# One P*V step per head group, behind its last mask, and a new written order of all engines' steps in an attention + MoE layer

## The chip, the cores and the metric

The kernel runs on one core of a Trainium2 chip. The metric is the device time of one execution in microseconds (us); the figure for a kernel is the median of its runs. Engines: PE is TensorE (PEld its weight loads), DVE is VectorE, ACT is ScalarE, POOL is GpSimd, SP is SyncE, which here only issues DMAs.

## What is computed

One layer with post-norm: x = layernorm(x + attention(x)), then x = layernorm(x + moe(x)), for x of 2 x 512 x 256 in float32.

```python
q, k, v = (x @ W.T, split into 16 heads of 16)        # S = 512, B = 2
scores = where(causal, -inf, q k^T / sqrt(16)); attn = softmax(scores)
out = (attn v) @ Wp.T
# moe: 8 experts of width 96, the two best by softmax(x @ router_w.T), weights normalised
h = silu(x gate_w^T) * (x up_w^T);  y = sum over experts of coeff * (h down_w^T)
```

## The kernel before

**One order for all engines.** PLAN_TEXT (line 59) is a written list of steps, each a word such as PV.2.1: a name, a group (or batch, or chunk) and a part. Every engine's program walks the same list and issues the instructions of the steps that are its own, so the list sets the order within each engine's queue. Between engines a step waits on semaphores counted from the list (`after`). A step that waits holds up everything behind it on its engine.

**Attention.** The 16 heads of each of 2 batches make 8 groups of 4 heads (g = 0 to 7). PJ (PE, line 711) projects q and k, PH (ACT, 429) and PL (DVE, 554) split them into a high and a low part, and FI (POOL, 301) issues the DMAs that fill the stacks of heads; VP (PE, 724) and VC (ACT, 434) make v. For each group: S1 (PE, 742 and the mask matmuls 753) computes scores in 5 units with queries on the partitions, and MX (DVE, 567) takes their row maxima. NM (PE, 759), NH (ACT, 441), NL (DVE, 573) and the SP steps NE and ND (321) put the negated maxima into the stack by DMA. S2 (PE, 774) computes the scores again, transposed and with the maximum subtracted, in 5 units; EX (ACT, 449 and 452) exponentiates them into pt, which has two buffers used by turns. PM (POOL, 367) zeroes one diagonal block of pt above the diagonal; there are 4 a group, the last of which waits for the last EX (MASK_NEEDS = 1, 3, 3, 4). PV (PE, 790) multiplies pt by v, with a row of ones for the sums, into one PSUM bank; there are 4 steps a group, with 512, 384, 128 and 256 columns (PV_ORDER), each of 4 heads, and step u waits for PM u alone. OC (ACT, 459) copies the bank out and waits for the last PV; PV of the next group waits for OC. OT (PE, 799) transposes back, ON (DVE, 581 and 584) divides by the sums. The score units are three PSUM tiles of two banks shared by S1 and S2; UNIT_TEXT says which step uses which, and a step waits for the MX or EX that read the unit last. Two single banks, 6 and 7, serve all small outputs in turn; PV uses 6 from its first step to its last. EX of group g waits for PV of group g - 2, since pt has two buffers.

**Around it.** OTR, OA, Y, YA (805, 466, 815, 590) make the output projection and the sum with x; YT, RS, LN (527 to 537, POOL 360) normalise; XT, XH, XL (823, 469, 599) transpose and split the result. RL, LC, RT, RK, TH, RW, RC, RD (832, 474, 839, 604 to 617, 477, 622 to 630, 846, 634) choose the experts; RK is a chain of small DVE instructions. LG (POOL, 410) issues loads of the gate and up weights, GH (ACT, 485) and GL (POOL, 375) split them; GL waits in its first step for the last fills, whose source it overwrites. WH and WL (490, 379) split the down weights. GG and GP (PE, 864) are the gate and up products, 12 chunks each of 2 halves; SG and GA (499, 501, 637), GM (647), CB (PE, 875), HM (655), HH (ACT, 511) and HL (POOL 383 or DVE 659) make the hidden values. The up product has one bank, so GP of chunk g + 1 waits for GM of chunk g; the coefficients have one bank, so CB waits for HM of the chunk before. DN (PE, 894) is the down product, YR (882) the residual, YS, RZ, LZ the last norm, OU (SP, 326) the stores. KO (POOL, 389 to 402) makes constants for the experts; OA and RL need them. ZS (POOL, 387) presets stacks.

The lines that the change touches on PE are these:

```python
elif step == "PV":
    j = PV_ORDER[u]
    after(pe, "PM", g, u)
    ...
    for h in range(QH):
        last = nc.tensor.matmul(pv_bank[32 * h:32 * h + VW, j * P:S], ...,
                                start=(u == 0), stop=(u == NT - 1), skip_group_check=True)
    last.then_inc(done["PV"], 1)
```

Of the kernel before, what the change touches and what calls it, by code (L numbers as in the profile page):

```python
# [64 lines left out]
NL.0.0 PL.1.3 VP.1.0 ND.0.0 MX.1.2 VP.1.1 S1.1.4 VC.1.0 MX.1.3 S1.2.0 VP.1.2 MX.1.4 FI.3.0 S2.0.0
VP.1.3 FI.3.1 EX.0.0 MX.2.0 FI.3.2 NM.1.0 S2.0.1 NH.1.0 S1.2.1 VC.1.1 NE.1.0 NL.1.0 S2.0.2 MX.2.1
EX.0.1 LG.0.0 ND.1.0 LG.0.1 EX.0.2 S1.2.2 PM.0.0 S2.0.3 MX.2.2 LG.0.2 PV.0.0 EX.0.3 LG.0.3 S1.2.3
PM.0.1 S2.0.4 MX.2.3 S1.2.4 FI.4.0 EX.0.4 PV.0.1 FI.4.1 FI.4.2 MX.2.4 GH.0.0 S2.1.0 GH.0.1 S1.3.0
PM.0.2 EX.1.0 PM.0.3 MX.3.0 PV.0.2 NM.2.0 S2.1.1 GH.0.2 PV.0.3 NH.2.0 EX.1.1 S1.3.1 NE.2.0 NL.2.0
S2.1.2 MX.3.1 OC.0.0 PM.1.0 S1.3.2 ND.2.0 EX.1.2 OT.0.0 MX.3.2 S2.1.3 PV.1.0 GH.0.3 EX.1.3 ON.0.0  # L70
S1.3.3 S2.1.4 GH.0.4 PM.1.1 MX.3.3 S1.3.4 GH.0.5 FI.5.0 EX.1.4 PV.1.1 FI.5.1 MX.3.4 S2.2.0 FI.5.2
GH.0.6 S1.4.0 EX.2.0 PM.1.2 MX.4.0 NM.3.0 S2.2.1 PM.1.3 NH.3.0 PV.1.2 EX.2.1 S1.4.1 NE.3.0 GL.0.0
NL.3.0 PV.1.3 MX.4.1 GL.0.1 GH.0.7 S2.2.2 ND.3.0 OC.1.0 S1.4.2 PM.2.0 EX.2.2 S2.2.3 MX.4.2 GL.0.2
OT.1.0 PV.2.0 GL.0.3 EX.2.3 ON.1.0 GL.0.4 S1.4.3 GH.0.8 S2.2.4 PM.2.1 GH.0.9 MX.4.3 S1.4.4 GH.0.10
PM.2.2 EX.2.4 PV.2.1 GL.0.5 MX.4.4 PV.2.2 GH.0.11 S2.3.0 PM.2.3 S1.5.0 EX.3.0 GL.0.6 NM.4.0 PV.2.3
MX.5.0 GL.0.7 S2.3.1 NH.4.0 OC.2.0 NE.4.0 S1.5.1 GL.0.8 NL.4.0 EX.3.1 S2.3.2 MX.5.1 OT.2.0 GL.0.9
ND.4.0 EX.3.2 S1.5.2 PM.3.0 ON.2.0 S2.3.3 GL.0.10 PV.3.0 EX.3.3 MX.5.2 GL.0.11 S1.5.3 PM.3.1 S2.3.4
MX.5.3 S1.5.4 EX.3.4 PM.3.2 PV.3.1 MX.5.4 PM.3.3 PV.3.2 S2.4.0 S1.6.0 EX.4.0 NM.5.0 PV.3.3 MX.6.0
NH.5.0 S2.4.1 OC.3.0 NE.5.0 S1.6.1 NL.5.0 EX.4.1 S2.4.2 MX.6.1 OT.3.0 ND.5.0 EX.4.2 PM.4.0 S1.6.2
ON.3.0 S2.4.3 PV.4.0 EX.4.3 MX.6.2 OTR.0.0 PM.4.1 S1.6.3 OA.0.0 PM.4.2 S2.4.4 MX.6.3 OTR.0.1 EX.4.4  # L80
PV.4.1 OA.0.1 PV.4.2 PM.4.3 S1.6.4 Y.0.0 MX.6.4 Y.0.1 PV.4.3 YA.0.0 S2.5.0 OC.4.0 S1.7.0 YT.0.0
EX.5.0 Y.0.2 MX.7.0 RS.0.0 Y.0.3 S2.5.1 YA.0.1 S1.7.1 EX.5.1 LN.0.0 NM.6.0 NH.6.0 PM.5.0 S2.5.2
NE.6.0 YT.0.1 EX.5.2 PV.5.0 S2.5.3 NL.6.0 RS.0.1 MX.7.1 ND.6.0 OT.4.0 EX.5.3 LN.0.1 S1.7.2 PM.5.1
S2.5.4 PM.5.2 PV.5.1 ON.4.0 WH.0.0 WH.0.1 WL.0.0 PV.5.2 MX.7.2 WH.0.2 XT.0.0 WL.0.1 WH.0.3 XH.0.0
WL.0.2 S1.7.3 WH.0.4 XL.0.0 WH.0.5 WL.0.3 MX.7.3 XT.0.1 EX.5.4 WL.0.4 XH.0.1 S1.7.4 WL.0.5 S2.6.0
XL.0.1 PM.5.3 EX.6.0 MX.7.4 RL.0.0 PV.5.3 LC.0.0 S2.6.1 OC.5.0 RT.0.0 S2.6.2 EX.6.1 RK.0.0 GG.0.0
GG.0.1 EX.6.2 PM.6.0 S2.6.3 SG.0.0 PV.6.0 TH.0.0 GA.0.0 EX.6.3 NM.7.0 S2.6.4 RW.0.0 GP.0.0 NH.7.0
PM.6.1 EX.6.4 GP.0.1 NE.7.0 NL.7.0 PM.6.2 PV.6.1 GM.0.0 PM.6.3 ND.7.0 RC.0.0 PV.6.2 RD.0.0 PV.6.3
GG.1.0 OC.6.0 OT.5.0 GG.1.1 ON.5.0 S2.7.0 SG.1.0 OT.6.0 EX.7.0 GA.1.0 S2.7.1 GP.1.0 ON.6.0 EX.7.1
S2.7.2 GP.1.1 EX.7.2 PM.7.0 S2.7.3 GM.1.0 CB.0.0 PV.7.0 EX.7.3 HM.0.0 S2.7.4 HH.0.0 PM.7.1 CB.1.0  # L90
GG.2.0 HM.1.0 EX.7.4 PM.7.2 PV.7.1 HL.0.0 HH.1.0 PV.7.2 GG.2.1 GP.2.0 PM.7.3 SG.2.0 GP.2.1 HL.1.0
GA.2.0 PV.7.3 GM.2.0 GG.3.0 OC.7.0 CB.2.0 GG.3.1 HM.2.0 GP.3.0 SG.3.0 OT.7.0 HH.2.0 GA.3.0 GP.3.1
HL.2.0 ON.7.0 GG.4.0 GM.3.0 OTR.1.0 OTR.1.1 OA.1.0 GG.4.1 OA.1.1 CB.3.0 SG.4.0 Y.1.2 HM.3.0 Y.1.3
GA.4.0 HH.3.0 HL.3.0 Y.1.0 YA.1.1 Y.1.1 YT.1.1 GP.4.0 YA.1.0 RS.1.1 GP.4.1 YT.1.0 GG.5.0 GG.5.1
# [12 lines left out]

# [33 lines left out]

# [791 lines left out]
```

## Time and profile before

| | us |
|---|---|
| median of 3 runs | 187.46 (186.38, 187.46, 188.54) |
| the profiled execution, own time | 186.22 |
| its span, first to last instruction | 184.4 |
| PE busy | 166.2 (90%) |
| DVE busy | 119.4 (65%) |
| ACT busy | 80.7 (44%) |
| POOL busy | 78.1 (42%) |
| mean granted clock of TensorE | 0.985 |

Busy time is time in which an engine has an instruction in work; the sum of idle time of the PE is 18 us. What the profiled execution has beyond its span, 1.8 us, lies before the first and behind the last instruction. In the stage tables a granted clock of 1.00 is 2.4 GHz and 0.50 is 1.2 GHz.

### The profile page before, as it was taken

Reading aid. Unit: us, or ns where it says so; the run is one execution under the profiler, and the core shown is the slowest. Engines: PE = TensorE matmul, PEld = TensorE weight load, DVE = VectorE, ACT = ScalarE, POOL = GpSimd, SP = SyncE. Lnnn points to the kernel's source line nnn. Section 1 sums busy time; section 2 is a strip of 40 time slices with the busy share of each in tenths; the row PEclk is TensorE's granted clock in tenths of the full one; section 3 lists DMA queues with packets and bytes.
Section 4 is the critical chain, followed back from the end, with each engine's and each line's share of the span. In section 5 each row is a group of like instructions: output and inputs, shape, how many; then the busy total and the mean of one; then the engine's idle time right before and its main releaser. Section 6 shows DMA issues by size and latency. Waiting matters only on the chain.

```text
span 184.4 us, 3149 instructions
## 1 busy us (share of the span) xinstructions
PE 166.2 (90%) x1187; PEld 105.6 (57%) x1187; DVE 119.4 (65%) x246; ACT 80.7 (44%) x124; POOL 78.1 (42%) x121
## 2 busy tenths in 40 slices
...
GB/s 100 383 372 283 362 41 3 150 211 317 18 327 21 0 11 0 4 4 0 4 0 4 4 0 4 0 0 0 2 4 0 0 0 47 71 0 0 0 0 114
DMA packets 4765, 13.17 MB, mean 71 GB/s; under 512 B 784, under 2 KB 1040, under 8 KB 4752
## 3 DMA queue, kind: packets, MB, share of 16 engines
...
q8 instruction: 9, 0.15, 0.3%
q14 instruction: 4, 0.03, 0.1%
...
## 4 chain that ended last, share of the span: by engine, by line
PE 73%; DMA 6%; POOL 6%; DVE 5%; issue 4%; ACT 4%; DVEq 0%; ACTq 0%; POOLq 0%
PE unit L864 17%; PE unit L894 9%; PE bank L790 8%; PE unit L774 5%; PE unit L742 4%; PE bank L724 4%; PE bank L815 4%; PE bank L711 4%; PE unit L711 3%; DMA early<-xT_dram 3%; DMA stack<-qk 3%; PE bank L875 3%; POOL pt L367 2%; PE bank L864 2%; PE unit L753 2%
## 5 line engine op out<-in xcount | busy, mean ns | idle before, releaser
L567 DVE TENSOR_REDUCE mx<-unit 128x2 f32<-128x1024 f32 (+3 forms) x56 | 48.7, 913 | 13.1 <-PE unit L753 12.9
L449 ACT ACTIVATE pt<-unit 128x1024 f32<-128x1024 f32 x32 | 32.2, 1025 | 8.9 <-PE unit L774 8.6
L864 PE MATMUL unit<-stack,qk 128*128 128x512 f32 x126 | 34.8, 409 | 0.5 <-DVE early L647 0.5
L367 POOL TENSOR_SCALAR_AFFINE_SELECT pt<-pt 128x512 f32<-128x512 f32 x32 | 20.6, 674 | 29.1 <-ACT pt L449 26.6
L790 PE MATMUL bank<-pt,vv 128*32 128x512 f32 (+3 forms) x256 | 23.1, 449 | 4.8 <-POOL pt L367 4.8
L864 PEld LDWEIGHTS unit<-stack,qk 128*128 128x128 f32 x126 | 22.1, 188 | 7.5 <-issue 2.7
L360 POOL TENSOR_TENSOR rstd<-var_eps,minus_half 128x2 f32<-128x2 f32 x8 | 5.7, 717 | 36.5 <-DVE var_eps L532 36.5
L774 PE MATMUL unit<-stack 64*128 64x512 f32 (+3 forms) x128 | 20.0, 371 | 0.4 <-ACT pt L449 0.4
L742 PE MATMUL unit<-stack 64*128 64x512 f32 (+3 forms) x128 | 18.8, 355 | 0.8 <-ACT pt L449 0.7
L742 PEld LDWEIGHTS unit<-stack 64*128 64x128 f32 x128 | 10.7, 193 | 9.7 <-issue 6.5
L894 PE MATMUL unit<-stack 128*128 128x256 f32 x120 | 16.0, 284 | 0.0
L774 PEld LDWEIGHTS unit<-stack 64*128 64x128 f32 x128 | 10.5, 190 | 9.6 <-issue 5.7
L894 PEld LDWEIGHTS unit<-stack 128*128 128x128 f32 x120 | 15.3, 190 | 0.9 <-DVE stack L659 0.2
L655 DVE SCALAR_TENSOR_TENSOR early<-bank,early 128x512 f32<-128x512 f32 x12 | 8.3, 691 | 10.1 <-PE bank L875 10.0
L301 POOL DMA_DIRECT2D stack<-qk x18 | 11.7, 800 | 7.0 <-ACT qk L429 5.0
L753 PE MATMUL unit<-mask,ident_b 64*128 64x128 bf16 (+2 forms) x160 | 12.8, 238 | 0.0
L790 PEld LDWEIGHTS bank<-pt,vv 128*32 128x32 f32 x256 | 5.6, 109 | 12.4 <-POOL pt L367 6.7
L647 DVE TENSOR_TENSOR early<-unit,early 128x512 f32<-128x512 f32 x12 | 8.3, 691 | 6.5 <-PE unit L864 6.2
L452 ACT ACTIVATE pt<-unit 128x1024 f32<-128x1024 f32 x8 | 8.2, 1024 | 7.9 <-PE unit L774 7.8
L383 POOL TENSOR_TENSOR stack<-early,stack 128x512 fp32r<-128x512 f32 x5 | 6.5, 1300 | 11.5 <-ACT stack L511 11.5
L511 ACT CAST stack<-early 128x512 fp32r<-128x512 f32 x10 | 6.2, 619 | 9.5 <-DVE early L655 9.2
L375 POOL TENSOR_TENSOR qk<-early,qk 128x256 fp32r<-128x256 f32 x12 | 8.5, 732 | 3.8 <-DMA stack<-qk 3.8
...
## 6 DMA issues: line engine op xcount, KB each, us to landing
...
```

The source lines that it names most:

```text
L301: pool.dma_start(stack[2 * b + c][n:P:PARTS, heads, :, :].bitcast(F32), src.bitcast(F32)).then_inc(filled[g], 16)
L367: nc.gpsimd.affine_select(out=v, in_=v, compare_op=ALU.is_ge, fill=0.0, base=0, pattern=[[0, QH], [1, P]], channel_multiplier=-1).then_inc ...
L375: nc.gpsimd.tensor_tensor(gu_lo[:, k, cols], gu_raw[:, k, cols], gu_hi[:, k, cols].bitcast(F32), ALU.subtract).then_inc(done["GL"], 1)
L449: nc.scalar.activation(p[:, :, u % 2, PT_AT[u]:PT_AT[u] + 512], scores[:, :, :], ACT.Exp, scale=SCALE).then_inc(done["EX"], 1)
L567: last = nc.vector.tensor_reduce(to, src, axis=AX.X, op=ALU.max)
L711: nc.tensor.matmul(dst[:, :], wqk[:, n // 2, n % 2, k, :], xT[:, k, g * S:g * S + S], start=(k == 0), stop=(k == KC - 1)).then_inc(done["P ...
L742: nc.tensor.matmul(scores[:, a, to:to + w], stack[g // 2][rows, h, 1, t * P:t * P + P], stack[g // 2][rows, h, 0, 0:w], start=(to == 0), s ...
L753: last = nc.tensor.matmul(diag, ident_b[rows, n, :], moving, start=False, stop=(n == 1), skip_group_check=True)
L774: last = nc.tensor.matmul(scores[:, a, to:to + w], stack[g // 2][rows, h, 0, j * P:j * P + P], stack[g // 2][rows, h, 1, j * P:S], start=T ...
L790: last = nc.tensor.matmul(pv_bank[32 * h:32 * h + VW, j * P:S], vv[:, g // NQ * NT + j, g % NQ * QH + h, :], pt[:, g % 2, 2 * (h % 2) + h ...
L864: last = nc.tensor.matmul(dst[:, :], w[:, k, col:col + P], x1T[:, part, b, k, :], start=(k == 0 and w is gu_lo), stop=(k == KC - 1 and w i ...
L894: last = nc.tensor.matmul(y_bank[b][u][:, t % 2 * D:t % 2 * D + D], h_hl[c][:, part, t * P:t * P + P], wd_hl[:, w, c, :], start=(c == 0 an ...
```

## The change

PV becomes one step a group. It waits for the last PM of its group and issues all 16 products in the order of before, with one signal at the end; EX and OC wait for that. The list has 598 steps in place of 622, 24 PV steps fewer and none more, and its order is new throughout. The units of the scores and the owners of bank 6 are written anew with it. The number of matmuls, copies, reductions and DMAs is the same.

```diff
-UNIT_TEXT = "01201201201202102102102102102102102102102102102120120120121010101101010010101010"
+UNIT_TEXT = "01201201201201201201020120012012102102012012010210210120120120120120120101010101"
...
-ON_BANK_6 = [('PJ', 1, 0), ('VP', 0, 2), ('PJ', 1, 6), ('VP', 1, 2), ('OTR', 1, 1), ('Y', 1, 2), ('XT', 1, 1)]
+ON_BANK_6 = [('PJ', 1, 0), ('VP', 1, 0), ('VP', 0, 2), ('PJ', 1, 6), ('OTR', 1, 1), ('Y', 1, 2), ('XT', 1, 1)]
...
                     if g >= 2 and u == 0:
-                        after(act, "PV", g - 2, NT - 1)
+                        after(act, "PV", g - 2, 0)
...
                 elif step == "OC":
-                    after(act, "PV", g, NT - 1)
+                    after(act, "PV", g, 0)
...
                 elif step == "PV":
-                    j = PV_ORDER[u]
-                    after(pe, "PM", g, u)
+                    after(pe, "PM", g, NT - 1)
...
-                    for h in range(QH):
+                    for n, j in enumerate(PV_ORDER):
+                        for h in range(QH):
...
-                                                start=(u == 0), stop=(u == NT - 1), skip_group_check=True)
+                                                    start=(n == 0), stop=(n == NT - 1), skip_group_check=True)
```

The waits of PJ on the loads are put so that any order of PJ steps is covered. The parts of the new list that the prediction speaks of, cut by engine:

```
PE, start:    PJ.0.0 PJ.0.2 PJ.0.3 PJ.0.1 PJ.0.4 PJ.1.4 PJ.1.0 PJ.1.1 PJ.1.5 PJ.0.6 PJ.0.5 PJ.0.7 PJ.1.2 S1.0.0
PE, group 0:  S2.0.0 S1.2.1 S2.0.1 S1.2.2 S2.0.2 S1.2.3 S1.2.4 S2.0.3 PJ.1.7 S1.3.0 S2.0.4 NM.2.0 S1.3.1 S2.1.0 S1.3.2 S1.3.3 S2.1.1 PV.0.0
PE, group 1:  S2.1.4 NM.3.0 S2.2.0 S1.4.1 S2.2.1 S1.4.2 S1.4.3 S2.2.2 PV.1.0
PE, group 2:  S2.2.4 OT.1.0 S2.3.0 S1.5.0 NM.4.0 S1.5.1 S1.5.2 S2.3.1 PV.2.0
PE, group 3:  S2.3.4 OT.2.0 S2.4.0 S1.6.0 S1.6.1 NM.5.0 PV.3.0
PE, group 5:  S2.5.4 S1.7.2 S1.7.3 OT.4.0 XT.0.0 PV.5.0 XT.0.1
POOL:         FI.5.0 FI.5.1 LG.0.2 FI.5.2 PM.2.0 PM.2.1 PM.2.2 PM.2.3 LG.0.3 GL.0.0 PM.3.0 PM.3.1 PM.3.2 PM.3.3 KO.0.0 PM.4.0 PM.4.1
              GL.0.1 GL.0.2 PM.4.2 GL.0.3 GL.0.4 PM.4.3 PM.5.0 GL.0.5 GL.0.6 RS.0.0 PM.5.1 RS.0.1 GL.0.7 PM.5.2 PM.5.3 GL.0.8 ... GL.0.11
DVE, batch 1: XL.1.0 XL.1.1 GA.5.0 RK.1.0 GM.5.0 GM.6.0 RW.1.0 HM.5.0 GM.7.0
PE, batch 1:  GG.6.0 RL.1.0 GG.6.1 GG.7.0 RT.1.0 GP.5.1 GG.7.1 GP.6.0 GP.6.1 GG.8.0
```

Before, POOL had `FI.5.0 FI.5.1 FI.5.2 PM.1.2 PM.1.3 GL.0.0 GL.0.1 PM.2.0`, KO came ahead of FI.3.0, DVE had `GA.5.0 GM.5.0 XL.1.1 XL.1.0 RK.1.0 RW.1.0 HM.5.0`, and PE began `PJ.0.0 PJ.0.1 VP.0.0 VP.0.1 PJ.0.2 PJ.0.3`.

## Rows read from the trace of the kernel before

**Rows 1.** The page: busy time, share of the span, instructions of each engine

```profile
PE 166.2 (90%) x1187; PEld 105.6 (57%) x1187; DVE 119.4 (65%) x246; ACT 80.7 (44%) x124; POOL 78.1 (42%) x121
```

**Rows 2.** Busy time by stage: stretch, its length, engines, clock, DMA share, GB/s

```profile
6.15:34.02 27.87, 27.07 (x139) 14.79 (x140) 18.58 (x24) 6.71 (x12) 20.23 (x32) 1.00 0.59 220
34.02:58.89 24.87, 19.62 (x211) 10.65 (x210) 17.69 (x26) 19.28 (x31) 14.57 (x25) 1.00 0.56 193
58.89:62.86 3.97, 3.97 (x32) 2.19 (x36) 1.40 (x3) 0.89 (x1) 3.92 (x6) 0.57 0.00 0
86.14:99.08 12.94, 10.59 (x99) 5.49 (x98) 9.45 (x22) 9.56 (x17) 7.29 (x11) 1.00 0.00 1
99.08:168.61 69.53, 69.53 (x410) 50.60 (x406) 40.85 (x121) 27.15 (x42) 15.68 (x18) 1.00 0.03 9
168.61:178.35 9.74, 9.06 (x61) 7.75 (x60) 5.33 (x9) 1.24 (x2) 0.00 (x0) 1.00 0.00 0
```

**Rows 3.** What PE waited for, whole span: total us, times, longest us

```profile
PE bank L790 <- POOL pt L367: 4.8, 5, 2.8
PE bank L724 <- DVE nm_lo L573: 0.7, 1, 0.7
```

**Rows 4.** The chain that ended last, 50 to 60 us: start, length, what

```profile
50.87 5.75 DMA stack<-qk
56.84 1.40 POOL qk L375 x2
58.24 0.60 POOL pt L367
58.89 1.45 PE bank L790 x8
```

**Rows 5.** Timeline of PE around PV steps: start, length, instructions

```profile
41.62 0.85 PE L790 MATMUL bank<-pt,vv 128*32 128x384 f32 x8
42.47 0.49 PE L774 MATMUL unit<-stack 64*128 64x512 f32 x2
...
52.74 0.43 PE L790 MATMUL bank<-pt,vv 128*32 128x128 f32 x8
53.09 0.49 PE L742 MATMUL unit<-stack 64*128 64x512 f32 x2
...
62.64 1.15 PE L790 MATMUL bank<-pt,vv 128*32 128x384 f32 x16
67.87 1.07 PE L790 MATMUL bank<-pt,vv 128*32 128x512 f32 x8
68.86 0.50 PE L742 MATMUL unit<-stack 64*128 64x384 f32 x4
70.18 1.07 PE L790 MATMUL bank<-pt,vv 128*32 128x384 f32 x16
71.18 0.50 PE L774 MATMUL unit<-stack 64*128 64x512 f32 x2
```

**Rows 6.** One full group period: same columns as rows 2

```profile
63.72:71.18 7.46, 7.46 (x93) 4.11 (x89) 6.27 (x11) 5.62 (x7) 6.24 (x10) 1.00 0.02 7
```

**Rows 7.** The page's costliest groups on ACT and POOL for pt

```profile
L449 ACT ACTIVATE pt<-unit 128x1024 f32<-128x1024 f32 x32 | 32.2, 1025 | 8.9 <-PE unit L774 8.6
L367 POOL TENSOR_SCALAR_AFFINE_SELECT pt<-pt 128x512 f32<-128x512 f32 x32 | 20.6, 674 | 29.1 <-ACT pt L449 26.6
```

**Rows 8.** Timeline of POOL: the first and the last instruction of KO

```profile
25.39 0.90 POOL L389 MEMSET minus_half<- 128x4 f32 x1
31.93 0.22 POOL L402 TENSOR_TENSOR wr<-wr_raw,wr 128x16 fp32r<-128x16 f32 x1
```

**Rows 9.** Timeline of DVE: first and last instructions of RK of batch 1

```profile
141.98 0.19 DVE L604 COPY lg<-bank 128x32 f32<-128x32 f32 x1 [3.39 <-PE bank L839]
143.80 0.29 DVE L617 TENSOR_TENSOR is_best<-iota_e,topf 128x32 f32<-128x32 f32 x2
```

**Rows 10.** The page's group of the products GM

```profile
L647 DVE TENSOR_TENSOR early<-unit,early 128x512 f32<-128x512 f32 x12 | 8.3, 691 | 6.5 <-PE unit L864 6.2
```

More of the change, by code:

```diff
@@ L65 @@
[L65 to L94, printed above, removed]
@@ new lines @@
+PJ.1.2 PH.0.3 PL.0.3 FI.2.0 S1.0.0 FI.2.1 S1.0.1 MX.0.0 S1.0.2 FI.2.2 PJ.1.3 ZS.0.0 MX.0.1 VP.1.0
+PH.1.1 PL.1.1 S1.0.3 ZS.0.1 S1.0.4 MX.0.2 VP.0.0 MX.0.3 VP.1.1 ZS.0.2 VP.0.1 VC.1.0 MX.0.4 S1.1.0
+VC.0.0 S1.1.1 MX.1.0 NM.0.0 VP.0.2 NH.0.0 NE.0.0 S1.1.2 NL.0.0 MX.1.1 S1.1.3 ND.0.0 VP.0.3 MX.1.2
+VP.1.2 VC.0.1 MX.1.3 S1.1.4 S1.2.0 VP.1.3 FI.3.0 MX.1.4 FI.3.1 PJ.1.6 VC.1.1 MX.2.0 NM.1.0 S2.0.0
+NH.1.0 S1.2.1 NE.1.0 EX.0.0 NL.1.0 S2.0.1 MX.2.1 EX.0.1 S1.2.2 ND.1.0 MX.2.2 S2.0.2 PM.0.0 S1.2.3
+EX.0.2 FI.3.2 MX.2.3 S1.2.4 S2.0.3 PJ.1.7 EX.0.3 MX.2.4 S1.3.0 PH.1.3 PM.0.1 S2.0.4 MX.3.0 PM.0.2
@@ new lines @@
+NM.2.0 EX.0.4 S1.3.1 NH.2.0 PM.0.3 S2.1.0 MX.3.1 S1.3.2 NE.2.0 EX.1.0 PL.1.3 S1.3.3 S2.1.1 NL.2.0
+PV.0.0 LG.0.0 EX.1.1 MX.3.2 ND.2.0 FI.4.0 LG.0.1 MX.3.3 FI.4.1 ZS.0.3 S2.1.2 OC.0.0 S1.3.4 EX.1.2
+S2.1.3 MX.3.4 OT.0.0 EX.1.3 S1.4.0 PM.1.0 ON.0.0 S2.1.4 EX.1.4 PM.1.1 MX.4.0 NM.3.0 S2.2.0 PM.1.2
+NH.3.0 S1.4.1 EX.2.0 FI.4.2 NE.3.0 NL.3.0 S2.2.1 MX.4.1 PM.1.3 EX.2.1 S1.4.2 ND.3.0 FI.5.0 MX.4.2
+S1.4.3 FI.5.1 S2.2.2 LG.0.2 PV.1.0 EX.2.2 FI.5.2 MX.4.3 PM.2.0 GH.0.0 S2.2.3 OC.1.0 S1.4.4 EX.2.3
+S2.2.4 MX.4.4 OT.1.0 EX.2.4 PM.2.1 S2.3.0 ON.1.0 S1.5.0 PM.2.2 EX.3.0 MX.5.0 NM.4.0 PM.2.3 S1.5.1
@@ new lines @@
+LG.0.3 NH.4.0 S1.5.2 GH.0.1 NE.4.0 NL.4.0 S2.3.1 GL.0.0 GH.0.2 PV.2.0 MX.5.1 EX.3.1 ND.4.0 MX.5.2
+GH.0.3 PM.3.0 GH.0.4 S2.3.2 OC.2.0 S1.5.3 EX.3.2 S2.3.3 MX.5.3 EX.3.3 S1.5.4 S2.3.4 MX.5.4 OT.2.0
+EX.3.4 PM.3.1 S2.4.0 PM.3.2 ON.2.0 S1.6.0 GH.0.5 S1.6.1 PM.3.3 GH.0.6 MX.6.0 NM.5.0 KO.0.0 PV.3.0
+NH.5.0 EX.4.0 NE.5.0 NL.5.0 MX.6.1 ND.5.0 S2.4.1 OC.3.0 S1.6.2 EX.4.1 S2.4.2 MX.6.2 OT.3.0 EX.4.2
+S2.4.3 ON.3.0 S1.6.3 EX.4.3 S2.4.4 MX.6.3 OTR.0.0 PM.4.0 S1.6.4 PM.4.1 OA.0.0 GL.0.1 EX.4.4 MX.6.4
+OTR.0.1 S1.7.0 GL.0.2 OA.0.1 S2.5.0 MX.7.0 PM.4.2 S2.5.1 EX.5.0 Y.0.0 GL.0.3 EX.5.1 Y.0.1 GL.0.4
@@ new lines @@
+PM.4.3 S2.5.2 GH.0.7 YA.0.0 S2.5.3 PM.5.0 EX.5.2 S1.7.1 YT.0.0 Y.0.2 GL.0.5 GH.0.8 GL.0.6 EX.5.3
+Y.0.3 MX.7.1 RS.0.0 PV.4.0 GH.0.9 YA.0.1 PM.5.1 YT.0.1 NM.6.0 LN.0.0 RS.0.1 S2.5.4 NH.6.0 S1.7.2
+OC.4.0 NE.6.0 GL.0.7 S1.7.3 NL.6.0 EX.5.4 LN.0.1 OT.4.0 PM.5.2 ND.6.0 PM.5.3 ON.4.0 GL.0.8 MX.7.2
+XT.0.0 GL.0.9 PV.5.0 XH.0.0 WH.0.0 XL.0.0 MX.7.3 XT.0.1 S1.7.4 XH.0.1 S2.6.0 GH.0.10 XL.0.1 S2.6.1
+GH.0.11 GL.0.10 MX.7.4 RL.0.0 EX.6.0 GL.0.11 GG.0.0 LC.0.0 EX.6.1 RT.0.0 GG.0.1 RK.0.0 S2.6.2 PM.6.0
+SG.0.0 GP.0.0 EX.6.2 GP.0.1 GA.0.0 TH.0.0 NM.7.0 S2.6.3 NH.7.0 S2.6.4 OC.5.0 NL.7.0 NE.7.0 GG.1.0
@@ new lines @@
+GM.0.0 EX.6.3 RW.0.0 GG.1.1 ND.7.0 WH.0.1 PM.6.1 GP.1.0 SG.1.0 PM.6.2 GP.1.1 WH.0.2 GA.1.0 WL.0.0
+WH.0.3 RC.0.0 EX.6.4 GG.2.0 WL.0.1 RD.0.0 GG.2.1 GM.1.0 WL.0.2 S2.7.0 WL.0.3 S2.7.1 EX.7.0 GP.2.0
+PM.6.3 OT.5.0 WH.0.4 S2.7.2 SG.2.0 ON.5.0 PV.6.0 EX.7.1 GA.2.0 EX.7.2 PM.7.0 S2.7.3 OC.6.0 S2.7.4
+EX.7.3 OT.6.0 GG.3.0 ON.6.0 EX.7.4 PM.7.1 GG.3.1 PM.7.2 CB.0.0 GP.2.1 PM.7.3 HM.0.0 GM.2.0 HH.0.0
+CB.1.0 PV.7.0 SG.3.0 HM.1.0 HL.0.0 GA.3.0 WL.0.4 CB.2.0 OC.7.0 GP.3.0 HM.2.0 WH.0.5 GG.4.0 HH.1.0
+OT.7.0 HL.1.0 GG.4.1 ON.7.0 GP.3.1 SG.4.0 WL.0.5 OTR.1.0 GM.3.0 OTR.1.1 OA.1.0 DN.0.0 GA.4.0 OA.1.1
@@ new lines @@
+CB.3.0 HH.2.0 DN.0.1 HM.3.0 HL.2.0 GG.5.0 HH.3.0 Y.1.0 Y.1.1 Y.1.2 YA.1.0 Y.1.3 YT.1.0 DN.1.0
+YA.1.1 RS.1.0 GP.4.0 YT.1.1 GP.4.1 DN.1.1 LN.1.0 RS.1.1 DN.2.0 HL.3.0 GM.4.0 GG.5.1 LN.1.1 CB.4.0
+SG.5.0 DN.2.1 HM.4.0 DN.3.0 HH.4.0 XT.1.0 HL.4.0 XT.1.1 XH.1.0 GP.5.0 XH.1.1 XL.1.0 DN.3.1 XL.1.1
+DN.4.0 GA.5.0 GG.6.0 RL.1.0 GG.6.1 LC.1.0 GG.7.0 SG.6.0 RT.1.0 GP.5.1 RK.1.0 GG.7.1 GP.6.0 GP.6.1
+GM.5.0 TH.1.0 GG.8.0 GM.6.0 SG.7.0 DN.4.1 RW.1.0 CB.5.0 GP.7.0 HM.5.0 GP.7.1 HH.5.0 GG.8.1 GM.7.0
+HL.5.0 RC.1.0 SG.8.0 GG.9.0 RD.1.0 GP.8.0 CB.6.0 DN.5.0 HM.6.0 GP.8.1 YS.0.0 GG.9.1 CB.7.0 SG.9.0
@@ L698, in _ @@
                     n, k = divmod(u, 2)
-                    if g == 0 and n % 2 == 0 and k == 0:
+                    if k == 0:
                         pe.wait_ge(ld_wqk[n // 2], 16)
-                    if g == 0 and n == 0:
+                    if g == 0:
                         pe.wait_ge(ld_xT[k], 16)
-                    if g == 1 and n == 0 and k == 0:
+                    elif k == 0:
                         pe.wait_ge(ld_xT[KC], 16)
```

33 lines of the change are left out of this document (12 added, 21 removed).

## The prediction

> **What bounds the kernel now.** I read the page's busy times first [rows 1]: PE 90%, DVE 65%, ACT 44%, POOL 42%. The reader is to see that PE is the bound over most of the span, so an edit can only pay by shortening PE's own stream or by removing a place where PE waits. The stage table [rows 2] says where those places are. From 99.08 to 168.61 PE has no idle time at all. The idle time lies in 6.15 to 34.02 (27.87 - 27.07 = 0.80 us), in 34.02 to 58.89 (24.87 - 19.62 = 5.25), in 86.14 to 99.08 (12.94 - 10.59 = 2.35), and in the last stretch ahead of the closing norm (9.74 - 9.06 = 0.68). That is 9.1 us. The list of PE's waits [rows 3] names the largest: PE waits 4.8 us in 5 places for the masks of pt on POOL, 2.8 of them in one place. The chain [rows 4] explains that one. The last fill of a stack takes until 56.62 to land (50.87 + 5.75), the first GL on POOL waits for it, PM.2.0 stands behind GL, and PV.2.0 can start at 58.89 only. Right behind it comes a second loss: the granted clock, 1.00 (2.4 GHz) up to there, drops to 1.2 GHz for most of the next 4 us, 0.57 in the mean; the other stages of the table before the close are at 1.00 [rows 2].
>
> **The change part by part,** against the profiled execution's own time of 186.22 us.
>
> *1. The fill no longer stops the masks.* In the new list four PM stand between FI.5.2 and the first GL (two before), and PM.2.0 is ahead of GL. The four wait for EX of group 2, of 1.0 us each [rows 7], so the 5.75 us of the landing [rows 4] pass beside them. The 2.78 us go. What comes next there is the last EX of group 2, counted in part 3.
>
> *2. The clock.* The drop came behind that one long idle time. From 58.89 to 62.64 PE did PV.2.0, S1.4.3, S2.2.4 and S1.4.4; the same four kinds took from 67.87 to 70.18 at full clock [rows 5]. 3.75 - 2.31 = 1.44 us go with the wait. If the drop came back elsewhere they would be kept.
>
> *3. PV behind the last mask.* From the end of S2.g.4 to PV.g there lie an EX of 1.02 us, a PM of 0.67 [rows 7] and three hand-overs, about 1.8 us. In the new list PE has between the two, at 0.2 to 0.5 us a step, some 2.2 us of steps for group 0, 2.7 for groups 1 and 2, 1.8 for group 3, 2.0 for group 5, and far more for 4, 6 and 7. So the wait is just covered when ACT and POOL are in time. What the block itself costs the others: it holds PE for 2.3 us instead of at most 1.0 at a time, and DVE and ACT get no new scores meanwhile, with three units as the only store. In a full period of 7.46 us DVE was busy 6.27, ACT 5.62 and POOL 6.24 [rows 6], so there is some slack, not much. I walked through the new order by hand, with these durations, from S2.0.0 to PV.2: PE waits nine times for a unit or a bank, 0.2 to 0.6 us each, 3.75 us in all, where the old order had 5.25 - 2.78 = 2.47 [rows 2, 4]. That adds 1.28. For groups 3 to 6, where the old order waited 2.35 us [rows 2], almost all of it between 86 and 96, the walk finds 2.1: 1.0 in small pieces in groups 3 and 4, and 1.1 at XT.0.0 (behind ON.4.0 and LN.0.1 on DVE) and at GG.0.0. That takes 0.25. Bounds of both together: 2 us less, if the slack of DVE (6.27 busy of 7.46) takes the small waits out, and 7.5 more (first rival).
>
> *4. PV in one piece saves PE time.* The second piece alone takes 0.85 us to the start of the next kind of step (41.62 to 42.47). The pair of second and third takes 1.00 together (70.18 to 71.18) [rows 5], against 0.85 and 0.35 (52.74 to 53.09) apart, so one joint saves up to 0.2. The new list has 24 joints, 6 of them were there before. With 0.10 to 0.15 for each of 18 joints, the first piece being 1.00 alone and about 0.88 by the rate of the second: 2.4 us off. Bounds 0 and 3.6. The Trainium skill (TensorEngine Tiling (Array Packing), Key Properties) has a rule for this: a change of tiling mode drains the engine. PV runs 128 x 32 tiles, its neighbours 64 x 128 ones, and the rows agree with it, 0.2 us a joint. By the rule alone each of 18 removed changes would be worth the same 0.2, and this term 3.6 in place of 2.4.
>
> *5. The start.* VP.0.0 and VP.0.1 (0.9 us each) move behind the first scores and only one more PJ comes ahead. PJ.0.1 no longer waits 0.13 for its load, and VP.1.0 does not wait 0.67 for NL [rows 3]. FI.0 can be issued 2.1 us sooner. 0.80 us go.
>
> *6. KO on POOL.* It takes from 25.39 to 32.15, of which the first 0.9 us lie beside the ZS ahead of it, so 5.9 by itself [rows 8], and now stands between PM.3.3 and PM.4.0. PM.4 is needed late (PE has 16 steps between S2.4.3 and PV.4.0), and OTR.0.0 is on the way when it ends. Cost 0. Without that cover: POOL then has 5.9 + 8 PM + 11 GL + 2 RS = 21 us of work in about 25 us before GG.0.0, which waits for the last GL. Bounds 0 and 4 (third rival).
>
> *7. The router of batch 1.* Before, GM.5.0 was ahead of RK.1.0 on DVE; now it is behind, and RK takes 2.12 us (141.98 to 144.10) [rows 9]. GP.6.0 waits for GM.5.0, since the up product has one bank. From the end of RT.1.0 PE has GP.5.1 and GG.7.1, 1.4 us; DVE has RK 2.12, GM 0.69 [rows 10] and hand-overs, 3.5 together after a start in parallel. PE waits 2.1 us at GP.6.0. Bounds 1 and 3. This is the clearest new stall in the list.
>
> *8. The end.* In the last 10 us the old order waited 0.68; by the walk GM.10.0 and HL.11.0 are in time, since LZ.0 and four DN steps stand between. 0.5 go. LZ.0.1 and the first two stores move behind HL.11.0, beside DN.11 and YR; the closing norm and stores stay 6.05 us.
>
> The sum: -2.78 -1.44 +1.28 -0.25 -2.4 -0.80 +0 +2.1 -0.5 = -4.8. 186.22 - 4.8 = 181.4 us for a profiled execution. The median shown is 1.24 above it (187.46), which I add: 182.7 us. All other steps have the same instructions, and their durations are kept.
>
> **The rivals.**
>
> *Starved by the block (slower).* Part 3 is thin: 1.8 us needed, 1.8 to 2.7 given. If ACT is one EX late (1.02 us) and POOL one PM or FI (0.65), PV.g waits 1.5 us and with it, on PE's queue, every score that DVE and ACT need next, so the lag isn't made up. Five groups (0 to 3 and 5) have no other cover: 7.5 us, which gives 182.7 + 7.5 = 190.2. It decides from 1.0 us a group. For it: PE waited for masks even with four small steps [rows 3]. Against: four of those five waits make only 2.0 us together, and had DMA issues of POOL ahead of them that now stand elsewhere. The walk has it at no more than 0.3.
>
> *More is gained.* DVE and ACT have their slack [rows 6], the small waits of part 3 don't come, and RK costs 1: 182.7 - 2 - 1.1 = 179.6; with 3.6 for the joints 178.4.
>
> *The gain is eaten.* POOL becomes the bound between 65 and 90 us by KO and GL, and GG.0.0 waits 4 us (part 6): 186.7, no change that can be told. For it: in the old order POOL did the GL during the time that was lost anyway.
>
> *The clock goes.* In the new order idle time comes in many pieces between 33 and 58. In the old order the short idle pieces left the clock at 1.00 [rows 2] and only the one of 2.78 was followed by a drop. Were 12 us of PE work at 1.2 GHz, at the 1.44 in 3.75 of part 2, that is 4.6 us more: 187.3. The Trainium skill (TensorE: Matmul & The Clock Gate, A second HAM failure mode: psum-queue depth-cycling) tells of such a kernel, in which frequent short idle times make the clock swing; the stage from 34.02 to 58.89, at 1.00 with 2.47 us of short idle pieces in it, does not agree.
>
> **How the numbers follow.** Forecast 0.56, more gained 0.15, gain eaten 0.14, clock 0.05, starved 0.10. A median of this kernel tells about 1%, 1.9 us, from no change. Faster by over that (below 185.6): forecast and more gained, and a little of the eaten case, 0.75. Within 1%: 0.14. Slower: starved and the worst of the clock, 0.11. The range goes from the better rival, 178.5, to between no change and the starved case, 187.5; the forecast's own range is 180 to 185.5.
>
> **What would show it.** In the changed profile: no wait of PE over 1 us before PV.2 and no clock of 0.5 near 60 us; PV of 2.2 to 2.5 us for its 32 instructions; PV.2 ending near 60 us where the old one ended at 65.3; a wait of PE of about 2 us at GP.6.0, released by DVE L647; PE work outside PV equal; KO beside scores, and GG.0.0 with less than 0.5 us of wait for GL. I am wrong if PV waits 1 us or more for PM in several groups, if GG.0.0 waits for GL, or if the clock falls in groups 0 to 3.

## The result, and the profile after

| | before | after |
|---|---|---|
| median, us | 187.36 (186.38 to 188.54, 4 runs) | 179.48 (178.43 to 181.71, 4 runs) |
| profiled execution, own time / span | 186.22 / 184.4 | 178.43 / 176.7 |
| ratio | | 0.956, 95% interval 0.946 to 0.966 |

The change makes the kernel 4.4% faster; forecast were 182.7 us and 2.5%. The ratio leaves out the run of 181.71, which is over 1.5% above the quickest and counts as slow, while the median has all four. A second measurement of the same kernel, further down (e11, 6 runs), gave 180.1 and 0.964 (0.959 to 0.969).

From the page of the changed kernel: the busy times, to be read against [rows 1], and the granted clock in 40 slices.

```profile
PE 161.5 (91%) x1187; PEld 106.9 (61%) x1187; DVE 120.3 (68%) x246; ACT 79.0 (45%) x124; POOL 77.8 (44%) x121
PEclk9999999999999999999999999999999999999998
```

The same 1187 matmuls keep PE busy 4.7 us less, and the drop of the clock is gone. The second line gives the clock of each slice in tenths, 9 being 90% of 2.4 GHz or more. The stage table of the changed kernel, for [rows 2]: stretch, its length, busy time of PE, PEld, DVE, ACT and POOL, clock, DMA share, GB/s.

```profile
6.15:33.00 26.85, 26.85 (x144) 15.39 (x146) 19.29 (x24) 6.68 (x13) 14.44 (x16) 1.00 0.66 248
33.00:47.00 14.00, 12.56 (x135) 7.26 (x134) 11.72 (x16) 9.92 (x13) 7.68 (x11) 1.00 0.37 108
47.00:58.90 11.90, 10.71 (x122) 6.31 (x124) 9.61 (x16) 9.08 (x15) 8.01 (x13) 1.00 0.63 208
...
100.00:160.00 60.00, 58.35 (x349) 43.01 (x349) 33.38 (x90) 21.77 (x36) 16.02 (x19) 1.00 0.00 1
```

The start is without idle time (0.80 before). From 33 to 58.9 PE idles 1.44 + 1.19 = 2.6 us where it idled 5.25. In the long stretch that was full before there are now 1.65. The waits of PE in the changed kernel, for [rows 3], name the new one.

```profile
PE unit L862 <- DVE early L645: 1.4, 1, 1.4
PE unit L740 <- ACT pt L447: 1.4, 3, 0.5
...
PE bank L821 <- DVE attn L582: 0.9, 1, 0.9
```

No wait for a mask is left (line 365 on POOL; it was line 367 before, with 4.8 us in 5 places). Of the new waits the one for DVE at L862 (GP.6.0, part 7 of the prediction) is the longest. The blocks themselves, in PE's timeline of the changed kernel:

```profile
51.66 2.36 PE L788 MATMUL bank<-pt,vv 128*32 128x512 f32 x32
53.95 0.50 PE L772 MATMUL unit<-stack 64*128 64x384 f32 x4
...
58.68 2.36 PE L788 MATMUL bank<-pt,vv 128*32 128x512 f32 x32
60.97 0.51 PE L772 MATMUL unit<-stack 64*128 64x384 f32 x4
```

Each block is 2.29 us to the start of the next step, and PV.2 ends at 61.0, where its last piece ended at 65.3. The predicted stall at GP.6.0 is there too. The lines show the last instructions of RK and the GM behind it on DVE, then PE, both of the changed kernel.

```profile
138.01 0.29 DVE L615 TENSOR_TENSOR is_best<-iota_e,topf 128x32 f32<-128x32 f32 x2
138.33 0.69 DVE L645 TENSOR_TENSOR early<-unit,early 128x512 f32<-128x512 f32 x1
```

```profile
136.88 0.86 PE L862 MATMUL bank<-stack,qk 128*128 128x512 f32 x3
139.17 2.09 PE L862 MATMUL unit<-stack,qk 128*128 128x512 f32 x8 [1.44 <-DVE early L645]
```

### The profile page after: what moved, and what is told of

Same layout as the page of the kernel before. It is cut to its first block, busy times and chain, and to the rows that moved or that the text cites. A ratio compares the mean times of both kernels' runs of the same rounds, so it can differ in the third digit from the quotient of the medians.

```text
span 176.7 us, 3158 instructions
## 1 busy us (share of the span) xinstructions
PE 161.5 (91%) x1187; PEld 106.9 (61%) x1187; DVE 120.3 (68%) x246; ACT 79.0 (45%) x124; POOL 77.8 (44%) x121
## 4 chain that ended last, share of the span: by engine, by line
PE 76%; DVE 11%; DMA 6%; ACT 3%; issue 2%; POOL 0%; DVEq 0%; SPq 0%
PE unit L862 18%; PE unit L892 10%; PE bank L788 8%; PE unit L740 6%; PE unit L772 5%; PE bank L722 4%; PE bank L709 4%; PE unit L709 4%; DVE mx L565 3%; DMA stack<-nm_lo 3%; PE bank L813 3%; DMA early<-wqk_dram 3%; PE bank L873 3%; PE unit L751 2%; PE bank L862 2%
## 5 line engine op out<-in xcount | busy, mean ns | idle before, releaser
L862 PE MATMUL unit<-stack,qk 128*128 128x512 f32 x126 | 35.1, 407 | 1.6 <-DVE early L645 1.4
L447 ACT ACTIVATE pt<-unit 128x1024 f32<-128x1024 f32 x32 | 31.9, 1025 | 6.1 <-PE unit L772 6.1
L862 PEld LDWEIGHTS unit<-stack,qk 128*128 128x128 f32 x126 | 21.9, 188 | 8.2 <-issue 4.0
L740 PE MATMUL unit<-stack 64*128 64x512 f32 (+3 forms) x128 | 18.8, 356 | 2.0 <-ACT pt L447 1.4
L772 PE MATMUL unit<-stack 64*128 64x512 f32 (+3 forms) x128 | 18.4, 359 | 0.9 <-ACT pt L450 0.5
L788 PE MATMUL bank<-pt,vv 128*32 128x512 f32 (+3 forms) x256 | 18.9, 436 | 0.0
L892 PE MATMUL unit<-stack 128*128 128x256 f32 x120 | 16.8, 288 | 0.0
L299 POOL DMA_DIRECT2D stack<-qk x18 | 11.9, 730 | 10.6 <-ACT qk L427 5.8
L740 PEld LDWEIGHTS unit<-stack 64*128 64x128 f32 x128 | 10.5, 185 | 8.1 <-issue 2.7
L772 PEld LDWEIGHTS unit<-stack 64*128 64x128 f32 x128 | 10.1, 185 | 6.5 <-issue 4.3
L788 PEld LDWEIGHTS bank<-pt,vv 128*32 128x32 f32 x256 | 7.2, 109 | 9.5 <-issue 9.1
L709 PE MATMUL unit<-early 128*128 128x512 f32 x16 | 7.3, 599 | 1.6 <-DMA early<-wqk_dram 1.6
```

Source lines behind the costliest of these rows:

```text
L299: pool.dma_start(stack[2 * b + c][n:P:PARTS, heads, :, :].bitcast(F32), src.bitcast(F32)).then_inc(filled[g], 16)
L447: nc.scalar.activation(p[:, :, u % 2, PT_AT[u]:PT_AT[u] + 512], scores[:, :, :], ACT.Exp, scale=SCALE).then_inc(done["EX"], 1)
L740: nc.tensor.matmul(scores[:, a, to:to + w], stack[g // 2][rows, h, 1, t * P:t * P + P], stack[g // 2][rows, h, 0, 0:w], start=(to == 0), s ...
L772: last = nc.tensor.matmul(scores[:, a, to:to + w], stack[g // 2][rows, h, 0, j * P:j * P + P], stack[g // 2][rows, h, 1, j * P:S], start=T ...
L862: last = nc.tensor.matmul(dst[:, :], w[:, k, col:col + P], x1T[:, part, b, k, :], start=(k == 0 and w is gu_lo), stop=(k == KC - 1 and w i ...
L892: last = nc.tensor.matmul(y_bank[b][u][:, t % 2 * D:t % 2 * D + D], h_hl[c][:, part, t * P:t * P + P], wd_hl[:, w, c, :], start=(c == 0 an ...
```

## The experiments

Beside the median each experiment is read by two numbers of its profile: the time from the start of S1.0.0 to the end of the last DN, which leaves the first 17 us out (why is told at e9 to e11), and PE's idle time from its first PJ on. Before: 159.6 and 9.1. After: 153.2 and 6.2. A second profile of the changed kernel (e11) has 153.2 and 5.9, so some 0.3 us can pass between idle time and work without a change of the kernel.

### e1 to e3: one half of the change at a time, in the old order

e1 is the old list with the first three PV steps of each group dropped and the last one made the block:

```diff
-... PV.1.0 ... PV.1.1 ... PV.1.2 ... S1.4.1 ... PV.1.3 MX.4.1
+... S1.4.1 ... PV.1.0 MX.4.1                  # the code of PV, EX, OC as in the change
```

> The old order with PV as one step at the place of its last piece, nothing else. My theory (the gain has two separate sources: PE time saved by the joints, about 3 us, and the masks of group 2 no longer standing behind GL, about 4.2 us with the clock): here PM.2.3 is still behind the first GL and the landing of the last fill, and PV.2 now needs all four masks, so PE waits 4 to 6 us at PV.2 and the clock drops; the joints give back 3. Span 184 to 188 (before: 184.4). Rival (one step per group is itself the gain, whatever the order): span 181.5 or less.

Measured: 197.64 us median, ratio 1.062 (1.055 to 1.070), span 194.9. That is far worse than either theory had it, though the wait at PV.2.0 is 2.5 us, less than the 4 to 6 expected: S1.0.0 to end takes 168.8 us, with 17.5 us of idle time, of which 5.0 are for masks. Why is told with e3.

e2 keeps the four PV steps and moves GL on POOL (only POOL's steps are shown):

```diff
-PM.1.3 GL.0.0 GL.0.1 PM.2.0 GL.0.2 ... GL.0.9 PM.3.0 GL.0.10 GL.0.11 PM.3.1 PM.3.2 PM.3.3 PM.4.0
+PM.1.3 PM.2.0 ... PM.3.3 GL.0.0 GL.0.1 GL.0.2 GL.0.3 PM.4.0 GL.0.4 GL.0.5 PM.4.1 PM.4.2 GL.0.6 PM.4.3 GL.0.7 ... GL.0.11
```

> The old order with its four PV steps, only the 12 GL steps moved on POOL from around PM.2 and PM.3 to behind PM.3.3, PM.4.0, PM.4.2 and PM.4.3. My theory: the wait of 2.78 us before PV.2.0 goes and with it the stretch at 1.2 GHz (1.44 us): span 184.4 - 4.2 = 180.2, 179.7 to 181.5 with what comes next. Rival (PE then waits for EX and units instead, since DVE and ACT are nearly as busy): span 182.5 or more. PE work outside the waits as before, 160.7 us at full clock.

Measured: 182.71 us, ratio 0.983 (0.975 to 0.991), span 180.1; S1.0.0 to end 155.5, which is 4.1 less than before, of 4.2 expected. The first line of PE's waits and the clock, of e2:

```profile
PE bank L790 <- POOL pt L367: 2.2, 4, 0.9
```

```profile
PEclk9999999999999999999999999999999999999998
```

The wait of 2.78 is out of the 4.8, the four others stay, and the clock with no such wait ahead of it stays at 2.4 GHz. Moving GL alone gives 4.1 of the 6.4 us that the whole change gives from S1.0.0 on; by the medians, in which the start counts too, it is 1.7% of 4.4%.

e3 is both edits together.

> Both edits in the old order: PV as one step at the place of its last piece, and GL later. My theory: the joints take 2.5 to 3 us of PE time off e2 in any order, of which waits for masks and units take back 1 to 2: span 178.2 to 179.7. Rival 1 (what the joints save, PE waits for masks, since the old order has little between S2.g.4 and PV.g): span as e2, 180.2, or above. Rival 2 (the block starves DVE and ACT): 182 or more.

Measured: 195.95 us, ratio 1.051 (1.042 to 1.060), span 193.7; S1.0.0 to end 168.2, 12.7 more than e2, with 14.6 us of idle time against 6.6. Three lines of PE's waits of e3, its clock, then PE's timeline ahead of the block of group 2 (64.61), and the lines of DVE's and ACT's waits for PE:

```profile
PE unit L772 <- DVE mx L565: 3.0, 5, 1.0
PE bank L788 <- POOL pt L365: 2.4, 2, 2.1
PE unit L772 <- ACT pt L447: 2.0, 3, 1.1
```

```profile
PEclk9999999997899996999787999999999999999995
```

```profile
62.05 0.34 PE L751 MATMUL unit<-mask,ident_b 64*128 64x256 bf16 x4
63.36 0.50 PE L772 MATMUL unit<-stack 64*128 64x512 f32 x2 [0.97 <-DVE mx L565]
63.67 0.45 PE L740 MATMUL unit<-stack 64*128 64x512 f32 x2
...
64.40 0.28 PE L757 MATMUL bank<-ident,mx 128*16 128x128 f32 x1 [0.18 <-DVE mx L565]
64.61 2.36 PE L788 MATMUL bank<-pt,vv 128*32 128x512 f32 x32
66.90 0.50 PE L772 MATMUL unit<-stack 64*128 64x512 f32 x2
```

```profile
DVE mx L565 <- PE unit L751: 17.1, 11, 5.4
ACT ot L457 <- PE bank L788: 25.3, 8, 4.6
```

The reader is to see two things that follow one another. With the first pieces gone, PE comes to S2 and NM before DVE has read the units, and waits. Then, from group 2 on, it starts the block at once, and now DVE waits for PE: 17.1 us in 11 places, where the kernel before has 12.9 in 14 and the changed one 8.0 in 15. ACT stands still too: it waits at OC (line 457) for the end of all eight blocks, 25.3 us, against 7.4 in 4 places in e2 and 6.6 in 6 in the changed kernel. What ran side by side now runs in turn. Of the 8.2 us of idle time that PE has from S1.0.0 on above e2, 3.3 are waits for DVE's maxima, 1.6 for ACT's exponentials and only 0.3 for masks; the rest is in small pieces and in one of 1.2 us at RC.0.0. The clock falls in four stretches, which the e2 order had none of. So starving by the block, the first rival of the prediction, is a true effect, but by DVE and ACT standing still, and not by late masks; it is stronger than I priced it. It did not decide the change. Whether the place of the block in the new order is why, e8 tests.

### e5, e6: the joints

e6 is the new order with four PV steps directly behind one another; e5 has them spread over the three PE steps ahead of the block:

```diff
-... S1.5.1 ... S1.5.2 ... S2.3.1 ... PV.2.0                                  # after
+... S1.5.1 ... S1.5.2 ... S2.3.1 ... PV.2.0 PV.2.1 PV.2.2 PV.2.3             # e6
+... PV.2.0 S1.5.1 ... PV.2.1 S1.5.2 ... PV.2.2 S2.3.1 ... PV.2.3             # e5
```

> The new order with PV as four steps again, one behind the other at the one place, each waiting for its own mask, so the same stream of instructions on PE with four signals. My theory (what saves is that no other kind of matmul stands between the pieces, not the number of signals): span as after, 176.7, within 0.5. Rival (the one signal and wait is worth something): 0.1 us or more a group, 177.5 or above.

> The new order with PV in four steps again, the first three each moved ahead of one of the three PE steps that stand before the block, so that other kinds of matmul lie between the pieces. My theory (the joints save about 0.3 to 0.35 us of PE time a group): PE work grows by 2.4 to 3 us; the pieces ahead also hold back the scores that are in store for DVE and ACT, waits change by -1 to +2: first PJ to last DN 166.5 to 169.5. Rival 1 (joints are worth nothing, the order is all): 164.6 to 165. Rival 2 (small pieces feed DVE and ACT better): waits fall by over 2 us, 164 or less.

e6: 180.30 us, ratio 0.965 (0.956 to 0.973), which overlaps the interval of the change; the profiled run took 181.53 us. S1.0.0 to end 153.5 against 153.2, of which 0.15 comes at VP.0.2 near the start, and 0.1 in all of the rest. PV takes 2.29 us a group, as after. The number of signals and waits is worth 0.3 us at most, under 0.04 a group; what counts is the stream. The span of 179.8 missed the expectation, by the start alone (see e9).

e5: 190.63 us, ratio 1.021 (1.012 to 1.029), S1.0.0 to end 163.8, 10.6 more than after and more than I expected. PE's timeline of e5 with the pieces of group 2:

```profile
63.18 0.85 PE L790 MATMUL bank<-pt,vv 128*32 128x384 f32 x8
63.96 0.50 PE L742 MATMUL unit<-stack 64*128 64x384 f32 x4
...
64.58 0.43 PE L790 MATMUL bank<-pt,vv 128*32 128x128 f32 x8
64.93 0.51 PE L774 MATMUL unit<-stack 64*128 64x512 f32 x2
65.37 0.64 PE L790 MATMUL bank<-pt,vv 128*32 128x256 f32 x8
65.94 0.50 PE L774 MATMUL unit<-stack 64*128 64x384 f32 x4
```

The pieces take 0.78, 0.35 and 0.57 us here to the next step, with 1.00 for the first one 2.70 together, against 2.29 joined: 0.14 us for each of three joints on PV's side. PV in all is 23.1 us against 18.3, of which 1.2 are group 0 at 1.2 GHz; all of S1 and S2 take 2.2 us more, 0.5 of it by the clock (S1.3.2, 1.07 us against 0.61). Idle time grows by 3.4 us, 1.3 of them before PV.0.0, which with its bank taken sooner waits for the last projection on it. I expected 2.4 to 3 us of work and found 7.2, or some 5.5 without the clock: about 3.6 on PV's side and 1.7 in S1 and S2, which I had left out. The pieces in e5 also stand ahead of the scores that the block of the changed kernel stands behind, so its idle time is not the price of the joints alone.

### e8: is it the stock of scores ahead of the block?

```diff
-... S1.4.2 ... S1.4.3 ... S2.2.2 LG.0.2 PV.1.0        ... S1.5.1 LG.0.3 ... S1.5.2 ... S2.3.1 ... PV.2.0
+... PV.1.0 S1.4.2 ... S1.4.3 ... S2.2.2 LG.0.2        ... PV.2.0 S1.5.1 LG.0.3 ... S1.5.2 ... S2.3.1
```

> The new order with two blocks moved ahead by three PE steps: PV.1.0 ahead of S1.4.2, S1.4.3, S2.2.2 and PV.2.0 ahead of S1.5.1, S1.5.2, S2.3.1. The kind and number of steps next to each block stay alike, so PE work should too. My theory since the merge in the old order cost 13.6 us (the block is affordable only behind two or three score steps that give DVE and ACT 2.3 us of work while it runs): DVE and ACT stand idle during both blocks, PE waits for their units afterwards, 1.2 to 2.4 us a block: first PJ to last DN 167 to 169.4, with a stretch at 1.2 GHz possible. Rival (what matters is only that PV comes late enough behind its masks, and these are nearly ready): 164.6 to 165.2.

Measured: 181.33 us, ratio 0.968 (0.960 to 0.976); S1.0.0 to end 157.0, 3.7 more than after; from the first PJ 168.3, in the expected range. DVE's timeline of e8, then of the changed kernel, around the blocks of groups 1 and 2:

```profile
53.17 3.78 DVE L565 TENSOR_REDUCE mx<-unit 128x2 f32<-128x768 f32 x5 [2.30 <-PE unit L751]
...
61.52 2.42 DVE L565 TENSOR_REDUCE mx<-unit 128x2 f32<-128x1024 f32 x3 [2.37 <-PE unit L751]
```

```profile
50.95 2.49 DVE L565 TENSOR_REDUCE mx<-unit 128x2 f32<-128x768 f32 x4 [0.24 <-PE unit L751]
54.96 1.23 DVE L565 TENSOR_REDUCE mx<-unit 128x4 f32<-128x1024 f32 x1 [1.53 <-PE unit L751]
...
58.31 2.40 DVE L565 TENSOR_REDUCE mx<-unit 128x2 f32<-128x1024 f32 x3
61.99 2.64 DVE L565 TENSOR_REDUCE mx<-unit 128x2 f32<-128x768 f32 x3 [1.28 <-PE unit L751]
```

With the block ahead of the three score steps (it starts at 50.16 and 58.58 in e8) DVE runs dry 0.6 to 0.7 us into it and then stands idle for 2.3 and 2.4 us. With the block behind them (51.66 and 58.68 in the changed kernel) DVE has 1.8 and 2.0 us of reductions left when it starts, and idles 1.5 and 1.3 us from near its end. PE's idle time grows by 1.7 us: 1.1 more for DVE's maxima, 0.3 more for ACT's exponentials, 0.8 for masks that came 0.2 and 0.6 us late, and 0.5 less elsewhere. The steps in a stretch at 1.2 GHz near 65 us take 1.1 us more; the last 0.9 us of work lie spread over S1, S2 and NM, against my expectation of equal work. So of the new waits the larger part is the stock of scores, but 0.8 us of them are for masks, and what the 2.0 us of work come from is not parted. DVE's stock and ACT's were moved together, and no run has one without the other.

### e7: KO

KO was put back ahead of FI.3.0, where the old order had it.

> The new order with KO back ahead of FI.3.0 on POOL. My theory (KO's 5.9 us at its new place are hidden, POOL isn't the bound between 65 and 90 us): PE from its first PJ to its last DN 164.4 to 164.8, as after. Rival (KO at its new place delays masks, GL and OA and so costs): 163.5 or less. If KO at its old place holds back FI.3 and the first masks, it gets worse: over 165.

Measured: 179.33 us (2 runs), S1.0.0 to end 153.1 against 153.2, first PJ to last DN 164.4. KO's 5.9 us are hidden at either place, as part 6 had it.

### e4: the stall at GP.6.0

```diff
-XT.1.1 ... GP.5.0 ... RT.1.0 GP.5.1 RK.1.0 ... GM.5.0
+XT.1.1 ... GP.5.0 GP.5.1 ... RT.1.0 GM.5.0 RK.1.0
```

> The new order with GP.5.1 right behind GP.5.0 on PE and GM.5.0 ahead of RK.1.0 on DVE. My theory (PE's wait at GP.6.0, 1.44 us after the change, is GM.5.0 standing behind the 2.12 us of RK.1.0): that wait goes to under 0.2, nothing comes in its place because the coefficients of batch 1 are needed 10 us later; PE from its first PJ to its last DN takes 163.1 to 163.4 us in place of 164.57. Rival (the chain RT, RK, TH, RW, RC, RD sets the time of CB.6 anyway): a wait of over 1 us appears at RC.1.0 or CB.6.0 and the time stays 164.5.

Measured: 178.39 us, ratio 0.946 (0.936 to 0.957); S1.0.0 to end 151.3, 1.9 less than after, and idle time 4.4 in place of 6.2. PE's timeline of e4, the transposes of the router's logits (RT.1.0) and what follows:

```profile
138.48 0.42 PE L837 MATMUL bank<-ident,lgT 16*128 16x16 f32 x4
138.82 0.97 PE L862 MATMUL bank<-stack,qk 128*128 128x512 f32 x3
139.62 2.23 PE L862 MATMUL unit<-stack,qk 128*128 128x512 f32 x9
```

GP.6.0 starts without a wait, right behind GG.7.1, and no other wait took its place. First PJ to last DN was 165.0 all the same, over what I expected; that is the start once more, 13.6 us to S1.0.0 in place of 11.4.

### e9 to e11: why runs of one kernel differ by 3 us

e6 and the changed kernel are step for step the same but for the first 12 us. PE's timeline there, of the changed kernel, then of e6:

```profile
1.25 3.17 PE L692 MATMUL unit<-pt 128*128 128x512 bf16 x7 [1.25 <-DVE pt L544]
6.01 4.56 PE L709 MATMUL unit<-early 128*128 128x512 f32 x10 [1.60 <-DMA early<-wqk_dram]
```

```profile
5.81 6.77 PE L711 MATMUL unit<-early 128*128 128x512 f32 x8 [1.40 <-DMA early<-wqk_dram]
```

That is 10 matmul records of the projections in 4.6 us, against 8 in 6.8 (each projection leaves two): in e6 they run at about half the speed until 12 us, when the trace's record of the clock goes to 2.4 GHz; in the changed kernel's profile it does so at 4.5 us. Ahead of it PE is the same in both, 7 warming matmuls and then idle until the first load has landed. e10 is the changed kernel with `WARM = 10` in place of 7, e9 is e4 with that, e11 the changed kernel itself.

> e4 (GM.5.0 ahead of the router) with 10 in place of 7 warming matmuls on PE ahead of the first load's landing. My theory (the 3 us by which runs of one kernel differ come from the moment at which the clock rises to 2.4 GHz: 4.1 to 5.1 us in some profiles, 8.7 to 12.0 in others, both with PE idle from 4.4 to 6.0 before the first PJ): without that idle stretch the clock rises before 6 us in every run, the runs of the kernel lie within 1 us, and from S1.0.0 on it takes 151.3 us. Median 176 to 177.5. Rival (the moment has nothing to do with what PE does before 6 us): spread of 2 us or more as before, median as e4, 178.4.

> The new order as it is, with 10 warming matmuls. My theory: all runs as the quick ones of the changed kernel, 178.0 to 179.0. Rival: 178.4 to 181.7 as without.

> The changed kernel once more, five rounds on one chip beside the two others. Both theories: the first PJ to S1.0.0 takes 11.4 us where the clock has risen by the first PJ and 13 to 14.5 where not, the rest 153.1 to 153.5 either way; median 178.4 to 180.3, ratio to the kernel before 0.955 to 0.965.

| | median, us | 6 runs | ratio |
|---|---|---|---|
| e11, after | 180.10 | 178.35 to 180.82 | 0.964 (0.959 to 0.969) |
| e10, after, 10 warming | 178.38 | 178.24 to 178.82 | 0.956 (0.952 to 0.959) |
| e9, e4, 10 warming | 176.28 | 176.21 to 177.01 | 0.945 (0.942 to 0.949) |

The spread falls from 2.5 us to 0.6 and 0.8, and the medians go to the quick end. In e10's profile the clock still rose only at 6.8 us, not ahead of 6 as expected, at a cost of 0.4 us. e9 beats both kernels.

## Why the prediction was right, and where it was short

The direction, the mechanism and the range held, but 179.48 us lies below the forecast's own range of 180 to 185.5. It lies where the rival "More is gained" had it, 179.6, which got a chance of 0.15: its conditions, hardly any small waits more in part 3 and a cheaper wait behind RK, came true in the main. The second measurement, 180.1, is just inside. By its own terms, measured from the two profiled executions (a step's time is from its start to the next start or its end, the rest is idle time):

| part | forecast | measured |
|---|---|---|
| 1 wait of PV.2.0 for the fill | -2.78 | -2.78 |
| 2 clock | -1.44 | -1.44 |
| 3 other waits, 33 to 59 us | +1.28 | +0.1 (2.47 to 2.59) |
| 3 other waits, 59 to 99 us | -0.25 | -0.4 |
| 4 PE work besides the clock | -2.4 | -3.3 |
| 5 start | -0.80 | -0.80, and a load 0.14 sooner |
| 6 KO | 0 | 0 (e7) |
| 7 router of batch 1 | +2.1 | +1.6 |
| 8 end | -0.5 | -0.7 |
| sum | -4.8 | -7.8 (span 184.45 to 176.68) |

*Part 3, the term most off.* "PE waits nine times for a unit or a bank, 0.2 to 0.6 us each, 3.75 us in all": there were seven, 2.6 us. The four largest, at S1.2.2, S1.2.4, S2.1.0 and S1.4.2, are 0.46 to 0.48 each. The prediction does not say at which steps the walk had its nine, so they can't be compared one by one. One thing made the walk too slow, as the trace shows: I had charged each reduction step with its whole duration, 1.23 to 1.29 us, where in the timeline above (58.31) two in a row take 2.40 together, 0.1 less. The prediction named the slack of DVE as a bound (2 us less) and then did not use it.

*Part 4.* PV alone went from 20.9 us (e2, where it runs at full clock) to 18.3, which is 0.145 a joint for 18 joints, at the top of my 0.10 to 0.15. The other 0.7 us were not forecast. Against the same steps of e2, those that stood beside a PV piece there take 0.25 us less and all others 0.4 less; S1 and S2 together are no shorter (35.8 us in e2, 36.0 after). What makes these 0.7 us is not shown. e6 and e5 show that PV's 2.6 us are the joints: the same four steps with the same semaphores, 2.29 us joined, 2.70 spread. The rule that a change of tiling mode drains the engine (the Trainium skill, TensorEngine Tiling (Array Packing), Key Properties) agrees; no run here parts the mode from the other differences between PV and its neighbours. At the 0.2 us a joint of the nearest rows this term would have been 3.6, against 3.3 measured for all of PE's work and 2.6 for PV.

*Part 7.* The wait was where the text put it, on the instruction named, at 1.44 us, with 0.14 more at GG.6.0. From the end of RT.1.0 to GP.6.0 it took 3.0 us, where I had 3.5, with too much for the hand-overs, and PE's two steps ahead of it took 1.6, not 1.4. e4 shows it to be avoidable, with 1.9 us gained.

*Parts 1 and 2* stand by themselves in e2: 4.1 us of 4.2, in the old order, without touching PV.

*The rivals.* "The gain is eaten" by KO and GL did not happen: GG.0.0 started without a wait. "The clock goes" did not happen in the changed kernel, but e3, e5 and e8 all show stretches at 1.2 GHz once PE idles more, and in e3 no single wait there but the one of 2.1 us is over 1.3. My objection to it, that short pieces leave the clock alone, holds for 2.5 us of them in 25 and not in general. "Starved by the block" had the right place and the wrong decider. I argued it by the cover between S2.g.4 and the last mask; in e3 and e8 the larger waits come from DVE and ACT having too few scores in store when the block begins. The prediction did not ask what they do during the block. The same omission is why e1 and e3 were expected at spans of 184 to 188 and 178.2 to 179.7 us and came out at 194.9 and 193.7.

*What stays open.* Of e3's 12.7 us, 8.2 are idle time and 4.5 are work, though the joints should have taken some 2.6 off that. Against the same steps in e2, and 2.29 us for a block, the steps in the four stretches at 1.2 GHz take 1.6, 1.7, 1.3 and 1.4 us more, 6.0 in all; some 1.1 us of work remain unexplained. What lets the clock rise early in one run and late in another with the same instructions was not found, only what ends it.
